# Soft-rope attention: which of its two score matrices gets two pairs of PSUM banks

### What is the reference?

```python
x = L0_attn_x                      # (8, 512, 128): 8 sequences, 16 heads of 8
q, k, v = heads(x @ Wq), heads(x @ Wk), heads(x @ Wv)
node_probs = softmax(x @ Wr, -1)   # 4 nodes per head
pos = clip(cumsum(node_probs) - node_probs, 0, 1023)
cos_w, sin_w = (node_probs-weighted cosines and sines of pos)
q_r = q * cos_w + rotate_half(q) * sin_w
k_r = k * cos_w + rotate_half(k) * sin_w
scores = q_r @ k_r.T * SCALE + log(node_probs @ node_probs.T + 1e-8)
scores = where(causal, scores, -inf)
out = (softmax(scores) @ v) @ Wo
x = layernorm(x + out)
...                                # two layers of local attention follow
```

### Which lines change?

The `maxima` of all chunks go through the pair M0, M0+1, so those of chunk k wait for the reductions of chunk k - 1. The `scores` alternate between S0, S0+1 (even chunks) and M0+2, M0+3 (odd chunks) up to chunk 173; they wait for the exponential of the last chunk that used the same pair. From chunk 174 on (pair 58) they all use S0, S0+1. The local stage's TensorE program waits in addition for 174 exponentials before its first product, since it uses banks 0 to 3. No product, reduction or exponential is added or dropped, and their order on each engine stays.

```diff
+LAST_TWO = 3 * 58
...
+    def scores_bank(k):
+
+        two = lambda j: j % 2 and j < LAST_TWO
+        return M0 + 2 if two(k) else S0, max((j + 1 for j in range(max(k - 2, 0), k) if two(j) == two(k)), default=0)
...
         def maxima(g, c):
...
-            if 3 * g + c >= 2:
-                done, chunk = divmod(3 * g + c - 2, 3)
+            if 3 * g + c >= 1:
+                done, chunk = divmod(3 * g + c - 1, 3)
                 pe.wait_ge(S["max_sb"], 4 * done + MAX_DONE[chunk])
...
-            first = M0 + 2 * ((3 * g + c) % 2)
+            first = M0
...
         def scores(g, c):
...
-            if 3 * g + c >= 1:
-                pe.wait_ge(S["E_sb"], 3 * g + c)
+            first, freed = scores_bank(3 * g + c)
+            if freed:
+                pe.wait_ge(S["E_sb"], freed)
...
-                        o = ps[64 * half:64 * half + 64, S0 + e, off:off + n]
+                        o = ps[64 * half:64 * half + 64, first + e, off:off + n]
...
         def maximum(g, c):
...
-            first = M0 + 2 * ((3 * g + c) % 2)
+            first = M0
...
         def weights(g, c):
...
-            act.activation(E[g % 2][...], ps[:, S0:S0 + 2, 0:n], ACT.Exp, scale=SCALE_A).then_inc(S["E_sb"], 1)
+            first, _ = scores_bank(3 * g + c)
+            act.activation(E[g % 2][...], ps[:, first:first + 2, 0:n], ACT.Exp, scale=SCALE_A).then_inc(S["E_sb"], 1)
...
         pe.wait_ge(rope["max_sb"], 4 * PAIR_COUNT)
+        pe.wait_ge(rope["E_sb"], LAST_TWO)
```

More of the change, by code:

```diff
@@ L422, in scores @@
                         rows = slice(64 * e, 64 * e + 64)
-                        o = ps[64 * half:64 * half + 64, S0 + e, off:off + 64 * half + 64]
+                        o = ps[64 * half:64 * half + 64, first + e, off:off + 64 * half + 64]
                         last = pe.matmul(o, ident_b[rows, rows], mask[rows, 1, half, 0:64 * half + 64], start=False, stop=True, skip_group_check=True)
@@ L746, in weights @@
             n = CHUNK_COLS[c]
-            act.activation(E[g % 2][:, :, CHUNK_OFF[c]:CHUNK_OFF[c] + n], ps[:, S0:S0 + 2, 0:n], ACT.Exp, scale=SCALE_A).then_inc(S["E_sb"], 1)
+            first, _ = scores_bank(3 * g + c)
+            act.activation(E[g % 2][:, :, CHUNK_OFF[c]:CHUNK_OFF[c] + n], ps[:, first:first + 2, 0:n], ACT.Exp, scale=SCALE_A).then_inc(S["E_sb"], 1)
         def from_bank(r, part):
```

### Where does the old version spend its time?

How to read it: one execution, slowest core, us unless ns; L and a number is a source line. 1 busy time by engine, 2 the same in 40 slices (tenths; PEclk the granted TensorE clock), 3 DMA queues, 4 the chain that set the end, 5 groups by cost and what they waited for, 6 DMA issues and landing times. The chain is left out here.

```text
span 1280.4 us, 33183 instructions
## 1 busy us (share of the span) xinstructions
PE 1166.3 (91%) x13643; PEld 602.2 (47%) x13643; DVE 915.5 (72%) x1496; ACT 678.4 (53%) x1074; POOL 565.1 (44%) x644
## 2 busy tenths in 40 slices
PE   5467999999999998997899999999999999999987
PEld 3223333333333333234556655665555556555554
DVE  7898787979786665756676667667766686777534
ACT  3325657666665555634355455545654555455443
POOL 5055455363735310445444543554356446544400
PEclk8787999999999999998999999999999999999999
DMA  2432335162524343005101220112022112202200
GB/s 64 121 89 48 89 72 126 40 141 41 123 54 95 96 123 86 18 1 134 47 12 45 55 56 10 47 55 55 10 56 63 29 45 55 55 11 56 55 26 17
DMA packets 60913, 77.51 MB, mean 61 GB/s; under 512 B 9010, under 2 KB 46684, under 8 KB 59740
## 3 DMA queue, kind: packets, MB, share of 16 engines
q1 hardware_dynamic: 60764, 75.40, 24.3%
HBM read 40.28 MB, written 19.92 MB: 47 GB/s over the span
## 5 line engine op out<-in xcount | busy, mean ns | idle before, releaser
L1873 POOL TENSOR_TENSOR b_W<-b_W,b_rot 128x512 f32<-128x512 f32 x128 | 160.8, 1276 | 267.8 <-DVE b_rot L1772 267.7
L747 ACT ACTIVATE a_E<-ps 128x768 f32<-128x768 f32 (+1 forms) x192 | 168.9, 880 | 134.3 <-PE ps L424 131.8
L602 DVE TENSOR_REDUCE a_mN<-ps 128x2 f32<-128x256 f32 (+3 forms) x256 | 202.6, 818 | 52.2 <-PE ps L398 51.8
L438 PE MATMUL ps<-a_E,a_v 128*36 128x512 f32 (+3 forms) x1024 | 178.6, 448 | 16.2 <-DVE a_Ot L622 8.7
L1235 PE MATMUL ps<-b_w_qkv,b_hT 128*128 128x512 f32 x384 | 186.8, 618 | 1.1 <-DVE b_v L1709 0.9
L1771 DVE TENSOR_TENSOR b_W<-ps,b_tab 128x512 f32<-128x512 f32 x128 | 87.9, 687 | 119.4 <-ACT b_sq L1530 119.2
L1520 ACT ACTIVATE b_E<-ps 128x512 f32<-128x512 f32 x128 | 69.5, 594 | 158.2 <-PE ps L1202 158.1
L1827 POOL TENSOR_TENSOR b_W<-b_W,b_rn 128x512 f32<-128x512 f32 x128 | 130.1, 1045 | 1.9
L392 PE MATMUL ps<-a_k,a_q 48*64 48x128 bf16 (+3 forms) x1024 | 79.1, 309 | 26.1 <-DMA a_k<-split_rows 16.5
L1235 PEld LDWEIGHTS ps<-b_w_qkv,b_hT 128*128 128x128 f32 x384 | 67.5, 191 | 74.3 <-issue 73.5
L438 PEld LDWEIGHTS ps<-a_E,a_v 128*36 128x36 f32 x1024 | 45.7, 112 | 115.1 <-issue 65.3
(11 more groups left out here) (241 smaller groups left out, 2366.7 us busy)
## 6 DMA issues: line engine op xcount, KB each, us to landing
a_Pq<-kept_probs SPq DMA_DIRECT2D x128, 72.0 KB
b_v_even<-b_v SPq DMA_DIRECT2D x16, 520.0 KB, 5.0
b_v_even<-b_v SPq DMA_DIRECT2D x16, 390.0 KB, 6.2
split_rows<-a_s SPq DMA_DIRECT2D x16, 384.0 KB, 2.6
a_q<-split_rows SPq DMA_DIRECT2D x32, 192.0 KB, 4.3
a_k<-split_rows SPq DMA_DIRECT2D x32, 192.0 KB, 5.8
split_rows<-a_s SPq DMA_DIRECT2D x16, 256.0 KB, 2.2
b_xT<-xs SPq DMA_DIRECT2D x16, 256.0 KB, 2.9
```

Source lines behind the costliest of these rows:

```text
L438: last = pe.matmul(ps[64 * e:64 * e + NODES * AUG, PV, P * j:SEQ], v2[:, j, at:at + NODES * AUG], E[g % 2][:, e, E_OFF[j]:E_OFF[j] + E_COL ...
L602: dve.tensor_reduce(mN[G_ % 2][:, i, 2 * pp:2 * pp + 2], ps[:, first:first + 2, off:off + P * i + P], AX_X, ALU.max).then_inc(S["max_sb"], 1)
L747: act.activation(E[g % 2][:, :, CHUNK_OFF[c]:CHUNK_OFF[c] + n], ps[:, S0:S0 + 2, 0:n], ACT.Exp, scale=SCALE_A).then_inc(S["E_sb"], 1)
L1873: pool.tensor_tensor(w, w, r, ALU.add).then_inc(S["add_sb"], 1)
```

### What were the times without the change?

| what | before |
|---|---|
| time, median of 3 runs | 1280.19 us (1279.43 to 1280.38) |
| the profiled execution's own time | 1282.19 us |
| its span in the trace | 1280.4 us |
| TensorE busy | 1166.3 us (91%) |
| VectorE busy | 915.5 us (72%) |
| ScalarE busy | 678.4 us (53%) |
| GpSimd busy | 565.1 us (44%) |
| mean granted TensorE clock | 0.972 of full |

### What was predicted before the run?

The prediction took TensorE to bound the soft-rope stage. It summed -14 us (exponential waits saved) + 24 (stops at the maxima) - 4 (overlap) = +6 us, to 1286 us, with 1270 to 1301 us in 8 cases of 10.

### Faster or slower?

The kernel now needs 3.2% more time.

The changed kernel takes 1321.12 us (median of 4 runs, 1320.31 to 1321.56), the kernel before 1280.29 us beside it: 40.8 us more, a ratio of 1.0317 (95% interval 1.0299 to 1.0335).

The account below looks back on a forecast made before the run.

Parts of the forecast that it names:

- TensorE sets the pace and each of its waits in this stage is late at the end: Soft-rope stage: TensorE is the busy engine, and every microsecond it waits there is late at the end.
- the nine tenths named: Soft-rope stage: TensorE was said to be busy for more than nine tenths of each steady stretch.
- The second pair for the scores gives about 14 us: Scores no longer wait for the exponential just before them; most of 15.6 us of TensorE waits goes, about 14 us saved.
- the 15.6 us that the forecast started from: TensorE's waits for the exponential before the scores, in 26 places, the longest 4.6 us, where ScalarE takes the sines.
- Where VectorE keeps up the single pair is free: TensorE leading VectorE by one chunk of maxima instead of two costs nothing where VectorE keeps up.
- the 60 reductions that waited for TensorE: Sign read from the profile that VectorE keeps up with the maxima, so that one pair is free there.
- VectorE falls behind in node softmax, positions and angles, one and a half stops of 2.7 us in each of six sequences, 24 us: Sequences behind the first two: TensorE stands at its maxima until late VectorE has reduced the chunk before, 24 us lost.
- the place that gave the 2.7 us: TensorE made maxima at 301.76 us; the chunk before was reduced only until 304.42 us, a 2.7 us stop with one pair.
- Other waits give back 4 us: Overlap of the new stops at the maxima with waits that stood there before gives back about 4 us.

Follow-up runs that it names:

- both edits: Changed kernel with Ot always after the reduction, and VectorE's probabilities, positions, turns and angles narrowed from the third sequence on: 1277.7 us, ratio 0.9978.

### Why was the prediction wrong?

The forecast was 1286 us, in a range of 1270 to 1301; the kernel took 1321.1 us, against 1280.3 before. The direction was right, the size wrong by a factor of seven in the difference (6 against 40.8 us).

The main cause of the measured loss is an order in VectorE's program. A step handles one pair of heads in three parts; the `maxima` are the scores that TensorE makes in PSUM for VectorE to reduce to row maxima. In the last part of steps 0, 3 and 4 of every eight it first waits for TensorE's weighted values and multiplies them (Ot), and only then reduces the maxima of that part. With two pairs of banks TensorE could fill the second pair meanwhile; with one it stands until the reduction ends. With only this order turned round the changed kernel took 1294.7 us instead of 1321.1, and the same edit moved the kernel before by 0.1% only (1283.3 us): the price of the change falls from 40.8 to 11.4 us, and 29.4 us hang on the order. In the traces TensorE's stops right after those steps fell from 36.1 to 7.3 us with this edit, and its stops at the maxima elsewhere stayed (29.8 and 28.1 us).

Point by point:

- *TensorE sets the pace and each of its waits in this stage is late at the end*: this held, though from 440 to 520 us TensorE was busy 71.0 of 80 us, a little under the nine tenths named. TensorE's waits for the maxima grew by 57 us (65.9 against 8.9), its waits for exponentials, Ot, the values and the loads of the turned maxima fell by 29 us (33.9 against 4.7). That leaves 28 us, and TensorE's busy time grew by 12.3 us; together 40 us, and the span grew by 39.4. Part of that growth is a lower clock, which the forecast did not have: from 130 to 540 us TensorE was granted 1.00 before, and in the changed kernel less in four places. The eight steps that hold two of them took 66.3 us, with TensorE busy for 59.3; the eight before and after took 62.8 and 62.7, with 55.4 and 55.3.
- *The second pair for the scores gives about 14 us*: too much. With the scores put back on one pair, and the maxima left on one, the kernel took 1327.3 us, so the second pair earned 6.2 us, give or take some 3. TensorE's waits for exponentials were 12.6 us in that kernel and 1.9 us in the changed one; 4.2 us of the difference turned up again as waits for maxima. And 2.0 of the 15.6 us that the forecast started from lay behind 520 us, where the change leaves one pair; they were still there after.
- *Where VectorE keeps up the single pair is free*: this is the step that failed. "Keeps up" was read from the 60 reductions that waited for TensorE. VectorE's waits for the weighted values, 34.4 us in 26 places in the same view, were not read. But an engine can be idle and still hold a bank: at one such place VectorE stood idle for 1.50 us waiting for the weighted values while finished maxima lay in the bank, and TensorE's next maxima started 3.15 us after the last ones instead of 1.40. The order was there to be read in VectorE's loop, which puts Ot ahead of the reduction under a condition that the prediction never looked at. It acts in all eight sequences: in steps 48 to 55, where VectorE has no softmax, positions or angles to do, a sequence took 59.0 us instead of 55.0, and 56.3 us with the order turned round.
- *VectorE falls behind in node softmax, positions and angles, one and a half stops of 2.7 us in each of six sequences, 24 us*: the mechanism exists but is small, and the place that gave the 2.7 us was itself one where Ot stands ahead of the reduction. The stop there (step 33) is 1.57 us in the changed kernel, 0.47 us with the order turned round. With those operations narrowed from the third sequence on, the changed kernel took 1302.9 us and the kernel before 1268.7, still 34.2 us apart; so this work accounts for some 6.6 us. Once the order is turned round it is 2.4 us (11.4 against 9.0), which is within the noise. That the direction came out right is luck in so far: the loss foreseen from this work is a small part of the one measured.
- *Other waits give back 4 us*: too little. The stops at the maxima hid nearly all others. TensorE's waits for Ot fell from 8.2 to 2.8 us, and those for the values of GpSimd, 6.9 us before, and for the loads of the turned maxima, 5.2 us, are not in the list after: 17.5 us together.

Left open: with both edits the changed kernel took 1277.7 us, 9.0 us more than the narrowed kernel before. Its trace has 12.8 us of stops at the maxima up to 120 us (4.9 in the kernel it is compared with) and 7.1 us of short ones after that. The first eight steps account for 3.6 us of the difference, and every eight from the third to the seventh for some 1.2 us. A likely reason is that the `maxima` products, the hand-over and a reduction of 1.0 to 1.2 us are longer than the shortest parts; this was not isolated.

The rule that TensorE has to wait for a whole bank, and not for the part of it that is free, is from the Trainium skill, "PSUM — Partial Sum Buffer", section "PSUM bank collisions raise a hardware error": accesses are to be guarded by bank and group of partitions, not by address. The kernel keeps to it: it waits for the reduction of the whole bank, and TensorE began 0.06 us after that had ended (354.71 + 1.21 = 355.92, then 355.98 us). That the rule is needed, and that a collision would raise an error, no run here shows.

### What carries over to other kernels?

A buffer is held from its first write until its reader has finished, and the reader's place in its engine's program counts, not its busy share. Before a pair of banks is taken away, follow each reader of that pair: list what its engine does between "the data is ready" and "the read starts", waits on other engines included, since a second buffer hides exactly that. If an instruction that waits for something else stands ahead of the read, turn them round first (here 26 us by one line); and set against the waits that go those that they covered: of 10.7 us less waiting for exponentials some 6 us reached the end.

### What did the runs show of the hardware that was not expected?

The granted clock of TensorE fell in the middle of the changed stage, where it was whole before (1.00 from 130 to 540 us). In the trace after, from 259 to 266 us, with another stretch, at the whole clock, beneath (from and to us, length, then busy us and instructions of TensorE's products, its weight loads, VectorE, ScalarE and GpSimd; granted clock, DMA share, GB/s):

```profile
259.00:266.00 7.00, 6.77 (x53) 1.62 (x53) 3.22 (x7) 0.71 (x2) 0.00 (x0) 0.54 0.01 4
...
345.00:352.00 7.00, 5.05 (x86) 2.11 (x84) 4.95 (x8) 5.38 (x9) 4.71 (x5) 1.00 0.39 135
```

TensorE had made three stops at the maxima, 0.73, 0.63 and 1.57 us long; in the third the clock went down (0.50 from 258.7 to 259.2 us):

```profile
253.53 0.36 PE L398 MATMUL ps<-a_k,a_q 48*64 48x384 bf16 x4 [0.73 <-DVE a_mN L609]
...
256.01 0.41 PE L398 MATMUL ps<-a_k,a_q 48*64 48x512 bf16 x4 [0.63 <-DVE a_mN L609]
...
259.23 0.32 PE L398 MATMUL ps<-a_k,a_q 48*64 48x128 bf16 x4 [1.57 <-DVE a_mN L609]
```

At the lower of its two levels (1.2 instead of 2.4 GHz) the next `maxima` came 265.65 - 259.23 = 6.4 us later, against 3.7 us at the same step of the next sequence of this kernel (from 325.58 to 329.31 us) and 3.8 us in the kernel before (from 301.76 to 305.52 us of its trace): 2.7 us for one fall. The same stops in the next sequence brought none, while the clock fell again at the same step of the one after it (0.66 from 387 to 392 us), and in two other places (0.66 from 285 to 290 us, 0.72 from 523 to 529 us). With Ot after the reduction one fall was left between 130 and 540 us (0.66 from 401 to 406 us). The Trainium skill, "TensorE: Matmul & The Clock Gate", Part 1, has it that "the default state is throttled, and activity releases the throttle"; the trace agrees in so far as TensorE lost the whole clock in a stretch with stops, 0.54 from 259 to 266 us, and not in one without them before the change. What such falls cost in sum was not measured by itself; it is part of the differences above.
